# Dispatch weights times projected tokens with 64 stationary columns instead of 128

### What does this kernel compute?

```python
logits = einsum('bnd,des->bnes', x_n, mu_n)           # 4 x 256 tokens x 16 experts x 128 slots
dispatch = softmax(logits, axis=1)                    # over the tokens
combine = softmax(logits.reshape(B, N, E * S), -1)    # over all slots
slot_in = einsum('bnd,bnes->besd', x_ln, dispatch)
h = gelu(einsum('besd,edh->besh', slot_in, W1) + b1)  # 64 hidden features for each slot
slot_out = einsum('besh,ehd->besd', h, W2) + b2
out = einsum('bsd,bns->bnd', slot_out, combine)
x = x + tanh(g_ffn) * out
```

### What was edited?

Each product of `h_step` becomes two, with 64 slots as stationary columns each. The first goes to partitions 0 to 63 of the same PSUM columns, the second to partitions 64 to 127, that is, to the lower and the upper half of the array's columns. The moving operand is the same 64 columns of `G` both times. There are twice as many matmuls and weight loads in this step; nothing else differs.

```diff
     GR = 32
+    HALF = S // 2
     NG = E2 // 2
...
                     for nt in range(NT):
-                        last = mm(bank[6 + c // 2][:, (e % 8) * H:(e % 8 + 1) * H],
-                                  disp[:, c % 2, nt, j * S:(j + 1) * S], G[:, nt, e * H:(e + 1) * H],
-                                  nt == 0, nt == NT - 1)
+                        for half in range(2):
+                            slots = slice(j * S + half * HALF, j * S + (half + 1) * HALF)
+                            last = mm(bank[6 + c // 2][half * HALF:(half + 1) * HALF, (e % 8) * H:(e % 8 + 1) * H],
+                                      disp[:, c % 2, nt, slots], G[:, nt, e * H:(e + 1) * H],
+                                      nt == 0, nt == NT - 1)
                 last.then_inc(pe_h, 1)
```

### Where does the old version spend its time?

One profiled execution on the slowest core, in us unless ns is written; L12 is line 12 of the kernel. 1 busy time (PEld: TensorE's weight loads), 2 busy tenths in 40 slices (PEclk: granted clock), 3 DMA queues, 4 the chain that ended last, 5 costly groups with the idle time before them and its releaser, 6 DMA issues.

```text
span 265.7 us, 5272 instructions
## 1 busy us (share of the span) xinstructions
PE 250.9 (94%) x1768; PEld 221.9 (84%) x1768; DVE 183.4 (69%) x397; ACT 157.7 (59%) x365; POOL 47.5 (18%) x64
## 2 busy tenths in 40 slices
PE   1899999589999999999999999999999999999995
PEld 1699858478999879898999888889999788889874
DVE  1576779997396795974687776864868756745752
ACT  3854478336983661649955641769927641489640
POOL 2103599940011010100110020100110110001200
PEclk9999779959999999999999999999999999999999
DMA  4997000200000001000000001000000000000001
GB/s 121 381 257 238 2 0 2 79 0 0 2 0 2 1 4 39 0 2 0 5 1 0 2 0 39 0 0 0 0 0 0 0 23 19 1 2 0 1 2 39
DMA packets 10708, 8.44 MB, mean 32 GB/s; under 512 B 5136, under 2 KB 9536, under 8 KB 10688
## 3 DMA queue, kind: packets, MB, share of 16 engines
q1 hardware_dynamic: 10256, 8.18, 10.5%
q10 hardware_dynamic: 432, 0.00, 0.1%
HBM read 7.13 MB, written 1.05 MB: 31 GB/s over the span
## 4 chain that ended last, share of the span: by engine, by line
PE 90%; DVE 2%; issue 2%; DMA 2%; ACT 1%; SPq 0%; POOL 0%; DVEq 0%; ACTq 0%
PE bank L959 71%; PE bank L1107 6%; PE bank L1075 5%; PE bank L1059 5%; DMA dT<-in_ctx 2%; PE bank L1009 1%; PE bank L972 1%; PE bank L1130 1%; DVE xc L676 1%; ACT L489 0%; PE bank L1156 0%; ACT junk L352 0%; DVE x_all L653 0%; DVE xc L672 0%; POOL columns L260 0%
## 5 line engine op out<-in xcount | busy, mean ns | idle before, releaser
L403 ACT ACTIVATE dT<-bank,columns 128x256 f32<-128x256 f32 x64 | 29.5, 473 | 27.9 <-DVE columns L704 27.2
L697 DVE TENSOR_SCALAR_CACHE_REDUCE lg<-bank,columns 128x512 f32<-128x512 f32 x32 | 23.9, 749 | 13.1 <-PE bank L959 12.7
L959 PE MATMUL bank<-mu_hi,xT_hi 128*128 128x512 f32 x64 | 27.6, 431 | 4.1 <-issue 3.6
L959 PEld LDWEIGHTS bank<-G,disp 128*128 128x128 f32 x256 | 29.9, 192 | 1.2 <-issue 0.7
L959 PE MATMUL bank<-G,disp 128*128 128x64 f32 x256 | 30.4, 274 | 0.1
L274 POOL TENSOR_TENSOR hid<-hid,b_bc 128x512 f32<-128x512 f32 x8 | 10.3, 1290 | 111.0 <-DVE hid L730 111.0
L959 PE MATMUL bank<-mu_lo,xT_hi 128*128 128x512 f32 x64 | 26.2, 409 | 0.0
L959 PE MATMUL bank<-mu_hi,xT_lo 128*128 128x512 f32 x64 | 26.1, 407 | 0.0
L704 DVE TENSOR_REDUCE columns<-bank 128x2 f32<-128x512 f32 x32 | 20.5, 683 | 6.5 <-PE bank L1059 6.5
L427 ACT ACTIVATE lg<-lg,columns 128x512 f32<-128x512 f32 x32 | 21.4, 727 | 0.0
L352 ACT ACTIVATE junk<-xc 128x256 uint8<-128x256 f32 x16 | 6.7, 417 | 22.0 <-DVE xc L612 17.1
(11 more groups left out here) (127 smaller groups left out, 659.8 us busy)
## 6 DMA issues: line engine op xcount, KB each, us to landing
lg<-in_L_ffn_mu SPq DMA_DIRECT2D x4, 512.0 KB, 7.5
x_all<-in_x SPq DMA_DIRECT2D x4, 256.0 KB, 4.4
dT<-in_ctx SPq DMA_DIRECT2D x4, 256.0 KB, 5.7
G<-in_L_ffn_W SPq DMA_DIRECT2D x2, 512.0 KB, 11.1
disp<-in_L_ffn_W SPq DMA_DIRECT2D x1, 1024.0 KB, 8.1
out_x<-x_all SPq DMA_DIRECT2D x8, 128.0 KB, 1.7
b_bc<-in_L_ffn_b SPq DMA_DIRECT2D x1, 512.0 KB, 3.7
gam<-in_L_ffn_gamma SPq DMA_DIRECT2D x1, 128.0 KB, 8.3
```

What stands on the lines that cost most here:

```text
L403: last = ac.activation(dT[:, c % 2, s % EPC, :], bank[2 + g % 2][:, j * N:(j + 1) * N], ACT.Exp, bias=nmax_s[:, s:s + 1], accum_out=Z_s[:, ...
L697: dv.tensor_scalar(lg[:, nt, c * CW:(c + 1) * CW], used(j % 2), rnorm[:, 1, nt:nt + 1], None, ALU.mult, ALU.max, accum_out=mx[:, nt, c:c + ...
L959: return pe.matmul(out_ap, lhsT, rhs, start=start, stop=stop, skip_group_check=True)
```

### How long did it take before?

| what | before |
|---|---|
| time, median of 3 runs (lowest to highest) | 266.97 us (266.8 to 267.35) |
| the profiled execution: time, span | 267.47 us, 265.7 us |
| TensorE matmuls busy | 250.9 us, 94%, 1768 instructions |
| TensorE weight loads busy | 221.9 us, 84%, 1768 instructions |
| VectorE, ScalarE, GpSimd busy | 183.4 us, 157.7 us, 47.5 us |
| chain that ended last | TensorE 90%, VectorE 2%, issue 2%, DMA 2%, ScalarE 1% |
| mean granted clock of TensorE | 0.973 |

### What did the forecast say?

The prediction took TensorE as the bound, with 90% of the chain that ended last and weight loads setting the pace in `h_step`. It summed 266.97 - 12 + 2.5 = 257.5 us, between 252.5 and 267.

### Faster or slower?

Change in run time: -3.1%.

The changed kernel took 258.72 us (median of 4 runs, 258.01 to 261.18) against 267.16 us before (266.8 to 267.77): a ratio of 0.969, 95% interval 0.965 to 0.973. It is 8.4 us faster. The span of the profiled execution fell from 265.7 to 256.0 us, the busy time of the matmuls from 250.9 to 239.7 us; TensorE still carries 88% of the chain that ended last (90% before), VectorE 4% (2% before).

The account below looks back on a forecast made before the run.

Parts of the forecast that it names:

- TensorE is the bound, and its loads set the pace.: In `h_step`, TensorE runs without a gap and loads of 128 columns follow each other every 117 ns.
- The halves run side by side.: In the changed `h_step`, two array halves overlap, so 512 passes take 18.4 us in place of 30.4, 12 us less.
- the slower kernel that the prediction priced at about 270 us: In `h_step`, halves don't overlap or instructions have a floor: 512 at 63 to 70 ns; chance of slower 0.19.
- 36 ns a pass, read from `Q_step`: In the changed `h_step`, each of 512 passes takes 36 ns, half of a pair, since `Q_step` shows halves overlapping.
- two signs in `Q_step`: In `Q_step`, matmuls pass every 117 ns though each streams about 213; loads of 136 ns cover only 63 ns each.
- The 72 ns for a pair: In the changed `h_step`, a pair of halves takes little more than one half alone, some 72 ns.
- 2.5 us come back, as waits of TensorE for VectorE and ScalarE.: On TensorE, some waits for disp, hid or act open up and take back about 2.5 us of the gain.

### Why was the prediction right?

It forecast 257.5 us, 252.5 to 267, by two terms: the changed products (`h_step`, dispatch weights times `G`) fall from 30.4 to 18.4 us of TensorE because two halves of the array work side by side, and 2.5 us of that is kept back for waits. Measured: 258.72 us against 267.16. The main cause is the one that it named: the two halves work side by side, and 512 passes of 64 columns cover 17.8 us where 256 of 128 columns covered 30.4.

- *TensorE is the bound, and its loads set the pace.* Right. In the kernel before, twice the moving columns in 7 of 8 of these products changed nothing (267.52 against 267.49 us). Loads of 128 columns followed each other every 117 ns over all (single ones every 111 to 112 ns within a stretch), and streams of 64 or of 128 moving columns both fit under them.
- *The halves run side by side.* Right, and the cause of the gain. With the same 512 matmuls ordered so that neighbours share a half, they cover 29.0 us, the kernel takes 268.02 us, and the gain is gone. A pass on one half alone has a pace of 57 ns, about half of the 117 ns of a full-width pass, so halving the columns by itself wins nothing; alternating halves brings it to 34 ns. This also answers the slower kernel that the prediction priced at about 270 us, with halves that do not overlap or a floor of 63 to 70 ns for each instruction: there is no such floor, and without the overlap the kernel took 268.02 us.
- *36 ns a pass, read from `Q_step`, a product that used both halves before the change.* Nearly right: 17.8 us / 512 = 35 ns. Of the two signs in `Q_step` one carries: its matmuls pass every 117 ns, though each streams for about 213. The other, that loads of 136 ns cover only 63 ns each, does not show two halves: with neighbours kept on one half, loads of 138 ns cover 53 ns each, so their records overlap there too. The 72 ns for a pair was not worked out from a row; inside a stretch a pair takes 58 to 59 ns, and the changes at its ends make up the rest.
- *2.5 us come back, as waits of TensorE for VectorE and ScalarE.* Too small, and wrong in its cause for most batches; that the time came within 1.2 us of the forecast is partly luck. Of the 12.6 us saved in the step, about 9.0 reached the span of the profiled execution (9.7 us less the 0.66 us that lie ahead of the first `h_step` and are scatter), so 3.6 came back; by the medians, which are 8.4 us apart, 4.2. In batches 1 and 2 the trace names no wait of a matmul: there the changes between 64 and 128 columns took it. The transposes right behind such a product last 1.02 instead of 0.88 us, in the changed kernel and with neighbours kept on one half alike; the weight loads pause 0.17 and 0.35 us in front of such a product; and one stretch more of 64 columns, with all work the same, made each batch 0.33 us longer. With half of these products left out and all columns at 128, the transposes stayed at 0.88 us. Only the last batch, which has no other layer woven in, lost to waits: TensorE idles 1.31 us there instead of 0.16, 0.62 us of it until VectorE has copied `disp` and 0.63 us until it has scaled `hid`, both behind sums of exponentials.

The Trainium skill says in "TensorEngine Tiling (Array Packing)", section "Key Properties", that different tiles of the array can load weights and multiply in parallel, and that a change of the tiling mode drains the engine. This trace agrees with the first: 34 against 57 ns a pass. With the second it agrees in that a change costs time, 0.33 us for one more stretch; that this is a drain was not shown by itself.

The Trainium skill's "TensorE: Matmul & The Clock Gate", section "The mechanism", says that weight loads overlap matmuls in flight only where the groups of rows differ. Here all operands use all 128 rows, and the traces differ from that. In the kernel before, with the full array, loads covered 29.9 of the 30.4 us that the matmuls covered, and twice the moving columns cost nothing, so loads ran under matmuls. With two halves, loads also ran beside each other: 31 ns each instead of the 53 ns (27.4 us / 512) on one half. The measurement decides: neither overlap needed different rows.

What stays open: inside a stretch a pair of halves takes 58 to 59 ns, and by estimate the load of 64 columns (117 - 56 = 61 ns) and the stream of 64 (53 ns) are about equally long, so which of them sets the new pace was not told apart.

### What carries over to other kernels?

Where a matmul moves few columns, look at the pace of its weight loads: if they are back to back and longer than the stream, the moving side is free, and the stationary side is where time can be won. Splitting the stationary columns into two halves of the array paid here only with products that alternate between the halves; sixteen passes on one half and then sixteen on the other won nothing. Each stretch between full-width products cost something (0.33 us here), so keep such products in few, long stretches. Read what came back period by period: a wall-to-wall busy TensorE whose unchanged neighbours have become longer is another story than a wait.

### What did the runs show of the hardware?

- Order alone is worth the whole gain: 512 identical passes took 17.8 us with the halves alternating and 29.0 us with them apart, while the records of single passes read 224 and 225 ns. The duration of one instruction tells nothing of the pace; count and covered time do, and so do the starts: a pair on two halves started every 58 to 59 ns, a single pass on one half as well.
- A stretch of 64-column products cost 0.33 us of TensorE time that no record names as a wait of a matmul: it shows as longer groups around it and as pauses of the weight loads of 0.17 and 0.35 us. The same longer piece (1.02 instead of 0.87 us) stands behind `Q_step` in the kernel before.
- Doubling the moving columns of a float32 product from 64 to 128 was free: 0.04 us in a period of 57.10 us.
